# Attention and mixture-of-experts layer: a prologue in another order, with three stack transfers, identity transposes beside the first scores, and maxima turned by transpose

## The chip, the cores and the metric

The kernel runs on one core of one Trainium2 chip. Times are device microseconds (us) of one execution. The five engines are called TensorE (PE), VectorE (DVE), ScalarE (ACT), GpSimd (POOL) and SyncE (SP, which here only issues transfers); ACTq and SPq are the sequencers of ACT and SP issuing a DMA.

## The reference: what is computed

One layer on x of 8 batches of 512 tokens of 128 numbers. Everything is f32.

```python
xn = layernorm(x)                                   # no scale, no bias
# attention, 16 heads of 8
qkv = xn @ qkv_w.T + qkv_b; q, k = rope(q), rope(k)
scores = where(causal, q @ k.T / sqrt(8), -inf)
out1 = softmax(scores) @ v, all heads side by side, @ out_w.T + out_b
# experts: 8, the best 2 of each token
gate = softmax(xn @ gate_w); the two best, shares rescaled to sum 1
out2 = sum over the two of share * (gelu(xn @ w1[e] + b1[e]) @ w2[e] + b2[e])
result = x + out1 + out2
```

## The kernel before, in words

**Groups and periods.** The 16 heads of a batch are four groups of four, so there are 32 groups g. The main loop (`step` of each engine) has one period for each group, and six *pairs* in a period: two heads and one of three chunks of the key or query axis. In period g PE does, pair by pair, the transposed scores T of group g (L1238, into the PSUM tile `st`, three banks used as a ring) and, two periods ahead, the plain scores S of group g + 2 (L1250, into `wk`, two slots). ACT takes the exponential of T (L757) for the product with v (L1294, "weigh"); DVE takes from S the maximum of each row (`maxima`, L900 to L911, negated, into `nm`). T must have the maximum subtracted, and this is done inside the product: q and k lie in `stack`, 32 rows for each head, and some rows of the q side hold the negated maxima against rows of ones on the k side. So the maxima go a long way: PE turns `nm` (128 x 16) to 16 x 128 (L1263, a matmul with the identity), DVE splits it in a high and a low part (`max_rows`, L920 and L922), and SP sends it to memory and back into the rows of `stack_q` (`put_mrows`, L440 and L447). It must land before the first T of its group.

**How q and k get into `stack`.** PE projects (L1314), ACT adds the bias (L671), POOL or DVE rotates (`rope_qk`), DVE (with ACT from batch 2 on) splits each into high and low f32r parts in `halves`, and four transfers per group (`put_pieces`, L416), three from `halves` and one of zeros, put them in place. `halves` may be written again when all four groups' transfers have landed. The rows of ones are set once (POOL, L561).

**The prologue.** Before the loop, the engines normalise x, project and rotate batches 0 and 1, stack batch 0 and do the plain scores and maxima of groups 0 and 1 (`first_scores` on PE, `maxima(0)` and `maxima(1)` on DVE). DVE measures mean and variance of each batch (`measure`), POOL takes the root (`root`, L539), DVE or, for batches 4 to 7, POOL normalises. PE fills its waits with transposes of the identity that nobody reads (`keep_busy`, L1351).

**Routing and experts.** In periods 1 to 5 DVE and POOL work out the routing in small steps beside the attention (`route_beside`). The buffer `xg_dram` of sorted tokens is first cleared by 12 transfers of 384 KB (`clear`, L718), issued by ACT four at a time at the start of periods 0, 1 and 2. POOL scatters the tokens from period 5 on; the 71 blocks of the experts run between batches 3 and 4.

**What sets the order.** All of it is written by hand: each engine runs its own list in order, semaphores join them. A wait on one engine holds back all that is behind it there. Each transfer that SP or ACT issues takes its sequencer 0.4 to 1.4 us here.

## Time and profile before

| | |
|---|---|
| median of 3 runs | 579.27 us (579.06 to 583.04) |
| profiled execution | 583.36 us, span 581.5 us, mean granted TensorE clock 0.949 |
| busy | PE 504.3, DVE 392.4, ACT 338.0, POOL 224.0 us |
| first plain scores (PE L1250) | at 32.80 us |
| first transposed scores (PE L1238), start of period 0 | at 51.05 us |
| starts of periods 1, 2, 3, 4 | 66.49, 80.30, 99.14, 113.55 us |
| starts of periods 5, 6, 7 | 126.60, 138.68, 150.81 us |

A period is read off PE: it starts with a row of L1238 and the form 32x512 that follows the sixth pair. In a row of the timeline the first number is the start, the second the time from the first start to the last end of the merged instructions, and what stands in brackets is the idle time just before, with what ended it. "PEclk" is the granted clock as a share of full speed: 1.00 is 2.4 GHz and 0.50 is 1.2 GHz.

### The profile page before, as it was taken

Reading aid. Unit: us, or ns where it says so; the run is one execution under the profiler, and the core shown is the slowest. Engines: PE = TensorE matmul, PEld = TensorE weight load, DVE = VectorE, ACT = ScalarE, POOL = GpSimd, SP = SyncE. Lnnn points to the kernel's source line nnn. Section 1 sums busy time; section 2 is a strip of 40 time slices with the busy share of each in tenths; the row PEclk is TensorE's granted clock in tenths of the full one; section 3 lists DMA queues with packets and bytes.
Section 4 is the critical chain, followed back from the end, with each engine's and each line's share of the span. In section 5 each row is a group of like instructions: output and inputs, shape, how many; then the busy total and the mean of one; then the engine's idle time right before and its main releaser. Section 6 shows DMA issues by size and latency. Waiting matters only on the chain.

```text
span 581.5 us, 13653 instructions
## 1 busy us (share of the span) xinstructions
PE 504.3 (87%) x4565; PEld 321.5 (55%) x4565; DVE 392.4 (67%) x827; ACT 338.0 (58%) x846; POOL 224.0 (39%) x238
## 2 busy tenths in 40 slices
PE   6867778888888888879999999999978988888886
PEld 4623333334444443459999999996444344444443
DVE  5956655787766767655666656665778778878843
ACT  1301654456666666656666666666765675665673
POOL 4499520058878878300000000000671583343350
PEclk8955995899999999989999999999999999999999
DMA  8270461220363154432222222220312423311121
GB/s 225 45 191 4 122 179 52 65 67 32 102 171 100 62 151 135 167 80 63 67 68 66 65 63 68 67 63 26 87 44 80 104 55 92 111 51 44 27 64 42
DMA packets 57844, 48.96 MB, mean 84 GB/s; under 512 B 8128, under 2 KB 47168, under 8 KB 57664
## 3 DMA queue, kind: packets, MB, share of 16 engines
q1 hardware_dynamic: 42768, 33.20, 20.7%
q0 software_dynamic: 4096, 8.40, 5.1%
q10 hardware_dynamic: 10928, 6.68, 4.1%
q8 instruction: 31, 0.51, 0.4%
q14 instruction: 21, 0.17, 0.1%
HBM read 17.38 MB, written 16.19 MB: 58 GB/s over the span
## 4 chain that ended last, share of the span: by engine, by line
PE 63%; DVE 20%; ACT 5%; issue 5%; SPq 2%; DMA 2%; ACTq 1%; DVEq 1%; POOL 1%; POOLq 0%
PE po L1294 12%; PE st L1238 11%; PE st L1459 11%; PE st L1259 7%; PE wk L1468 5%; PE st L1468 5%; PE wk L1276 4%; DVE nm L900 4%; ACT probs L757 4%; DVE nm L911 4%; DVE nm L905 3%; SPq L416 2%; DVE nm L907 2%; PE wk L1263 2%; PE st L1314 2%
## 5 line engine op out<-in xcount | busy, mean ns | idle before, releaser
L757 ACT ACTIVATE probs<-st 128x384 f32<-128x384 f32 (+1 forms) x384 | 181.0, 523 | 135.7 <-PE st L1259 124.1
L911 DVE TENSOR_REDUCE nm<-wk 128x2 f32<-128x1024 f32 (+2 forms) x129 | 122.6, 953 | 27.5 <-PE wk L1276 26.3
L1238 PE MATMUL st<-stack 32*128 32x512 f32 (+3 forms) x512 | 94.4, 403 | 51.1 <-DVEq L909 21.0
L1238 PEld LDWEIGHTS st<-stack 32*128 32x128 f32 x512 | 45.6, 188 | 139.9 <-ACT probs L757 89.4
L808 ACT ACTIVATE scratch<-st,scratch 128x128 f32<-128x128 f32 x284 | 80.9, 368 | 50.2 <-PE st L1459 50.2
L1250 PE MATMUL wk<-stack 32*128 32x512 f32 (+3 forms) x512 | 94.2, 406 | 8.2 <-ACTq L678 4.2
L572 POOL TENSOR_TENSOR scratch<-scratch,rope_sb 128x512 f32<-128x512 f32 x14 | 17.9, 1276 | 196.1 <-ACT scratch L671 190.3
L1294 PE MATMUL po<-probs,v_sb 128*9 128x512 f32 (+3 forms) x1024 | 88.9, 443 | 0.0
L637 POOL DMA_INDIRECT late<-y_dram,place x64 | 60.7, 949 | 67.7 <-DVE acc L1161 54.7
L1459 PE MATMUL st<-scratch 128*128 128x128 f32 x568 | 80.1, 285 | 4.3 <-ACT scratch L801 3.1
L1459 PEld LDWEIGHTS st<-scratch 128*128 128x128 f32 x568 | 70.6, 195 | 8.1 <-issue 3.5
L630 POOL DMA_INDIRECT xg_dram<-xn_room,place x64 | 62.4, 976 | 18.9 <-issue 18.9
L900 DVE TENSOR_REDUCE nm<-wk 128x2 f32<-128x512 f32 x64 | 44.3, 692 | 35.4 <-PE wk L1276 32.6
L1276 PE MATMUL wk<-maskb,identb 128*128 128x128 bf16 (+1 forms) x384 | 63.3, 249 | 0.0
L1259 PE MATMUL st<-maskt,identb 128*128 128x128 bf16 (+1 forms) x384 | 63.1, 247 | 0.0
L1250 PEld LDWEIGHTS wk<-stack 32*128 32x128 f32 x512 | 45.5, 195 | 11.8 <-DVE nm L911 5.5
L1112 DVE COPY scratch<-xn_room 128x516 f32 x71 | 30.4, 429 | 29.3 <-issue 27.9
L905 DVE TENSOR_REDUCE nm<-wk 128x2 f32<-128x768 f32 x31 | 29.7, 957 | 27.4 <-PE wk L1276 27.4
L1259 PEld LDWEIGHTS st<-maskt,identb 128*128 128x128 bf16 x384 | 22.0, 98 | 36.7 <-issue 29.4
L1116 DVE COPY late<-w_sb 128x640 f32 x71 | 35.0, 494 | 10.0 <-DVE attn L940 0.3
L1468 PE MATMUL st<-late,scratch 128*128 128x128 f32 x288 | 39.0, 280 | 0.4 <-issue 0.4
L1276 PEld LDWEIGHTS wk<-maskb,identb 128*128 128x128 bf16 x384 | 31.3, 100 | 12.0 <-issue 9.7
(136 smaller groups left out, 660.5 us busy)
## 6 DMA issues: line engine op xcount, KB each, us to landing
stack<-halves SPq DMA_DIRECT2D x92, 128.0 KB
xg_dram<-late ACTq DMA_DIRECT2D x12, 384.0 KB, 4.3
late<-xg_dram SPq DMA_DIRECT2D x71, 64.0 KB, 1.8
y_dram<-scratch SPq DMA_DIRECT2D x71, 64.0 KB, 1.6
xn_room<-in_w_dram SPq DMA_DIRECT2D x1, 2064.0 KB, 7.8
acc<-in_x_dram SPq DMA_DIRECT2D x8, 256.0 KB, 5.3
w_sb<-in_w_dram SPq DMA_DIRECT2D x8, 256.0 KB
stack<-zeros SPq DMA_DIRECT2D x28, 64.0 KB
```

The lines of the kernel that those rows point to most:

```text
L630: nc.gpsimd.indirect_dma_start(xg_dram[:, :], bass.IndirectOffsetOnAxis(place[:, c, t:t + 1], 0), xn[:, t, :], None).then_inc(tokens_scatt ...
L757: nc.scalar.activation(probs[i % 2][:, 2 * gp + h, at:at + w], st[:, n % ST_BANKS, 0:w], ACT.Exp, scale=SCALE).then_inc(st_free, 1)
L808: last = nc.scalar.activation(h[k.p][:, c, :], h_ps[k.p][:, c * P:c * P + P], ACT.Gelu, bias=w1_e[k.p][:, F + c:F + c + 1])
L900: nc.vector.tensor_reduce(nm[i % 2][:, 1, g], both, AX.XY, ALU.max, negate=True).then_inc(second_tiles, 1)
L911: nc.vector.tensor_reduce(dst, src, AX.X, ALU.max, negate=True).then_inc(wk_free[w], 1)
L1238: last = nc.tensor.matmul(st[:, (n + h) % ST_BANKS, col:col + width], k[r, i_k, kt * P:kt * P + P], q[r, i_k, kt * P:S], start=piece == 0, ...
L1250: nc.tensor.matmul(out, q[r, i_q, j * P:j * P + P], k[r, i_q, 0:width], start=piece == 0, stop=False, skip_group_check=True)
L1259: nc.tensor.matmul(diag, identb[:, :], mask, start=False, stop=True, skip_group_check=True).then_inc(st_full, 1)
L1276: last = nc.tensor.matmul(diag, identb[:, :], mask, start=False, stop=True, skip_group_check=True)
L1294: last = nc.tensor.matmul(po[32 * g:32 * g + HD + 1, kt * P:S], v_sb[b.n % 2][:, kt, 4 * i + g, :], probs[i % 2][:, g, o:o + w], start=kt ...
L1459: last = nc.tensor.matmul(h_ps[k.p][:, c * P:c * P + P], w1_e[k.p][:, c * P:c * P + P], xgT[k.p][:, :], start=True, stop=True)
L1468: last = nc.tensor.matmul(y_ps[k.p][:, 0:D], h[k.p][:, c, :], w2_e[k.p][:, c * D:c * D + D], start=c == 0, stop=c == FC - 1)
```

## The change

Seven things are changed; no arithmetic on live data is different except that the maxima of periods 0 on are turned by PE's transpose in place of a matmul.

1. **Three transfers in place of four for batches 0 and 1.** DVE sets both `stack_q` to zero as its very first work, and the transfers of zeros are dropped there (`landed` counts 3 x 16 for the first two batches). SP puts all three pieces of group 0 first, then two pieces of groups 1 to 3; ACT puts the third of those, behind two more of its evacuations.
2. **POOL in another order**: the ones in `stack_k` are set at the very start, the root of batch 1 comes straight behind that of batch 0, and the rotation of batch 1 stands before the roots and normalisations of batches 4 to 7.
3. **Keeping PE busy**: 44 identity transposes at the start in place of 24, and four behind each of the 12 pairs of `first_scores`.
4. **Maxima of group 0** go through a ring bank of `st` of their own (`turn_first`, `first_rows`), before the maxima of group 1 and not in the middle of them.
5. **Maxima of all other groups** are turned by `nc.tensor.transpose`, not by a matmul.
6. **Clears** are issued by SP: eight in period 2, two each in periods 3 and 4.
7. Batch 1's split on DVE stands at pairs 0 and 2 of period 0 (was 3 and 5), its transfers are spread over periods 0 and 1, and the split of batch 2 is done whole by DVE. The extra ring entry shifts the banks of `st` by one, and the two PSUM tiles of the experts' output swap.

```diff
-PIECES = 4 * 16
+KEEP = 4
+CLEARS = {2: range(8), 3: range(8, 10), 4: range(10, 12)}
+PIECES = (3 * 16, 4 * 16)
+def landed(batches):
+    return PIECES[0] * min(batches, 2) + PIECES[1] * max(batches - 2, 0)
-RING_PRO = [("QK"[k], h, b) for b in range(2) for k in range(2) for h in range(2)]
+RING_PRO = [("QK"[k], h, b) for b in range(2) for k in range(2) for h in range(2)] + ["ROW"]
-                put_pieces(sp, b.n, i, range(4))
+                put_pieces(sp, b.n, i, range(3 if b.n < 2 else 4))
...
+            sp.wait_ge(q_zeroed, 2)
             sp.wait_ge(split, 2)
-            for i in range(NI):
+            put_pieces(sp, 0, 0, range(3))
+            for i in range(1, NI):
                 put_pieces(sp, 0, i, (0, 1))
             put_mrows(0)
...
-                    if period == 0:
-                        stack(Batch(1), 0)
-                    if period == 1:
-                        for k in range(1, NI):
-                            stack(Batch(1), k)
+                    if period < 2:
+                        stack(Batch(1), 2 * period)
+                        stack(Batch(1), 2 * period + 1)
...
+                    if period in CLEARS:
+                        sp.wait_ge(blank_set, 1)
+                        for k in CLEARS[period]:
+                            clear(CLEAR * k)
...
+            for t in stack_k:
+                nc.gpsimd.memset(t.bitcast(F32), 1.0).then_inc(ones_set, 1)
             root(0)
+            root(1)
...
+            rope_qk(Batch(1), 0)
+            rope_qk(Batch(1), 1)
             for b in range(POOL_NORM, NB):
-                if b == POOL_NORM + 2:
-                    rope_qk(Batch(1), 0)
-                    rope_qk(Batch(1), 1)
                 root(b)
...
-            act.wait_ge(zeros_set, 1)
-            act.wait_ge(ones_set, 2)
-            act.wait_ge(split, 2)
-            for i in range(NI):
-                put_pieces(nc.scalar, 0, i, (2, 3))
             for b in range(2, POOL_NORM):
                 evac_xt(b)
+            act.wait_ge(ones_set, 2)
+            act.wait_ge(q_zeroed, 2)
+            act.wait_ge(split, 2)
+            for i in range(1, NI):
+                put_pieces(nc.scalar, 0, i, (2,))
...
-                    if b.n == 0 and i < 3:
-                        act.wait_ge(blank_set, 1)
-                        for k in range(4 * i, 4 * i + 4):
-                            clear(CLEAR * k)
...
-                    if i in (2, 3) and most:
+                    if i in (2, 3) and most and b.n > 0:
                         split_high(b.plus(2), i - 2)
...
+            for t in stack_q:
+                nc.vector.memset(t.bitcast(F32), 0.0).then_inc(q_zeroed, 1)
             nc.vector.memset(po[:, :], 0.0).then_inc(v_ones_set, 1)
...
+            def first_rows():
+                n = ring("ROW", None, "pro")
+                dve.wait_ge(st_full, n + 1)
+                src = st[0:G * TJ, n % ST_BANKS, 0:P]
+                nc.vector.tensor_copy(mrow[0][:, 0, :], src).then_inc(mrow_high_ready, 1)
+                dve.wait_ge(mrow_high_ready, 1)
+                nc.vector.tensor_tensor(mrow[0][:, 1, :], src, mrow[0][:, 0, :].bitcast(F32),
+                                        ALU.subtract).then_inc(st_free, 1)
...
             for pair in range(PAIRS):
                 maxima(0, None, 0, pair, "pro")
-            measure(6)
-            measure(7)
+            first_rows()
             for pair in range(PAIRS):
-                maxima(1, None, 1, pair, "pro", pair == 1)
-                if pair == 1:
-                    dve.wait_ge(first_reduced, 1)
-                    max_rows(0, ("S", 1, 1), None, "pro")
+                maxima(1, None, 1, pair, "pro")
+                if pair in (2, 4):
+                    measure(5 + pair // 2)
...
-                    last = nc.tensor.matmul(wk[0:G * TJ, w, 0, 3 * P:4 * P], nm[turns % 2][:, :, :].rearrange("p j g -> p (j g)"),
-                                            ident[:, :], start=True, stop=True, skip_group_check=True)
+                    last = nc.tensor.transpose(wk[0:G * TJ, w, 0, 3 * P:4 * P], nm[turns % 2][:, :, :].rearrange("p j g -> p (j g)"),
+                                               ident[:, :])
...
-            keep_busy(24)
+            keep_busy(44)
...
+            def turn_first():
+                n = ring("ROW", None, "pro")
+                pe.wait_ge(st_free, n + 1 - ST_BANKS)
+                pe.wait_ge(nm_done, 1)
+                nc.tensor.matmul(st[0:G * TJ, n % ST_BANKS, 0:P], nm[0][:, :, :].rearrange("p j g -> p (j g)"),
+                                 ident[:, :], start=True, stop=True).then_inc(st_full, 1)
...
                 for pair in range(PAIRS):
-                    scores(g, None, g, pair, "pro", g - 1 if pair == 1 and g > 0 else None)
+                    scores(g, None, g, pair, "pro")
+                    for _ in range(KEEP):
+                        nc.tensor.transpose(st[:, (ring("ROW", None, "pro") + 1) % ST_BANKS, 0:P], ident[:, :], ident[:, :])
+                    if g == 1 and pair == 0:
+                        turn_first()
```

In what follows the rows are of one engine's list, a line number of its own kernel first.

POOL, the start of its list, before:

```order
L533 AFFINE_SELECT ident<-ident 128x128
L539 TENSOR_TENSOR rstd<-rstd,half 128x4
L543 MEMSET maskb 128x256
L546 AFFINE_SELECT maskb<-maskb 128x256
L548 MEMSET maskt 128x256
L550 AFFINE_SELECT maskt<-maskt 128x256
L553 CAST identb<-ident 128x128
L539 TENSOR_TENSOR rstd<-rstd,half 128x4
L555 MEMSET late 128x768
L556 MEMSET zeros 32x512
L558 COPY vb_sb<-qkb_sb 128x128
L539 TENSOR_TENSOR rstd<-rstd,half 128x4
```

and the same place in the change, where the ones in `stack` and both roots now stand ahead of the masks:

```order
L548 AFFINE_SELECT ident<-ident 128x128
L558 MEMSET stack 128x2048 x2
L554 TENSOR_TENSOR rstd<-rstd,half 128x4 x2
L561 MEMSET maskb 128x256
L564 AFFINE_SELECT maskb<-maskb 128x256
L566 MEMSET maskt 128x256
L568 AFFINE_SELECT maskt<-maskt 128x256
```

The ones stood behind the third root before; they are nine instructions further forward now.

DVE, the maxima of groups 0 and 1 in the change (before, the two measurements stood together between the groups, and the split of the maxima, `mrow`, stood behind the second pair of group 1):

```order
L919 TENSOR_REDUCE nm<-wk 128x2 x3
L908 TENSOR_REDUCE nm<-wk 128x2
L915 TENSOR_REDUCE nm<-wk 128x2
L982 CAST mrow<-st 16x128
L984 TENSOR_TENSOR mrow<-st,mrow 16x128
L919 TENSOR_REDUCE nm<-wk 128x2 x2
L908 TENSOR_REDUCE nm<-wk 128x2
L919 TENSOR_REDUCE nm<-wk 128x2
L855 BN_STATS stats<-acc 128x6 x4
```

The split of group 0's maxima reads `st` now and has the whole of group 1 behind it.

PE, in the first scores of the change, around the turn of group 0's maxima (L1402 are the identity transposes, L1392 is `turn_first`):

```order
L1268 MATMUL wk<-stack 128x512 x2
L1294 MATMUL wk<-maskb,identb 128x128 x2
L1402 MATMUL st<-ident 128x128 x4
L1392 MATMUL st<-ident,nm 16x128
L1268 MATMUL wk<-stack 128x384 x2
L1294 MATMUL wk<-maskb,identb 128x128 x2
L1402 MATMUL st<-ident 128x128 x4
```

Before, the scores and their masks followed one another with nothing between, and the turn stood between scores and mask of group 1's second pair.

## Rows read from the trace of the kernel before

**Rows 1.** The page, part 4: shares of the chain that ended last.

```profile
PE 63%; DVE 20%; ACT 5%; issue 5%; SPq 2%; DMA 2%; ACTq 1%; DVEq 1%; POOL 1%; POOLq 0%
```

**Rows 2.** Windows: span, engines' busy us, PEclk, DMA share, GB/s; periods 0, 2, 3, 6.

```profile
51.05:66.49 15.44, 12.21 (x80) 6.71 (x80) 8.51 (x14) 8.93 (x18) 11.10 (x10) 0.76 0.01 4
...
80.30:99.14 18.84, 14.09 (x102) 6.99 (x103) 10.57 (x20) 7.50 (x16) 0.03 (x1) 0.64 0.52 142
99.14:113.55 14.41, 12.59 (x99) 5.89 (x100) 10.87 (x22) 6.79 (x15) 0.00 (x0) 0.76 0.23 55
...
138.68:150.81 12.13, 9.86 (x107) 5.42 (x107) 8.03 (x14) 7.97 (x16) 10.20 (x10) 1.00 0.34 106
```

**Rows 3.** Windows again: busy are PE, PEld, DVE, ACT, POOL in this order.

```profile
24.00:28.60 4.60, 3.10 (x25) 2.58 (x24) 4.50 (x24) 0.17 (x1) 0.74 (x1) 1.00 0.62 119
...
32.80:51.00 18.20, 13.74 (x58) 5.97 (x58) 15.06 (x35) 0.52 (x1) 17.73 (x20) 0.50 0.37 106
...
85.60:99.10 13.50, 10.81 (x75) 5.46 (x73) 7.72 (x15) 5.47 (x12) 0.00 (x0) 0.50 0.33 90
...
256.30:263.10 6.80, 5.53 (x27) 5.54 (x27) 1.75 (x5) 2.73 (x11) 0.00 (x0) 0.50 0.14 40
```

**Rows 4.** Timeline of DVE in the prologue.

```profile
0.92 0.48 DVE L839 MEMSET po<- 128x512 f32 x1 [0.77 <-PEq L1537]
...
11.21 1.76 DVE L858 TENSOR_SCALAR xn_room<-acc,mv,rstd 128x128 f32<-128x128 f32 x4 [1.54 <-POOL rstd L539]
...
15.67 3.31 DVE L868 TENSOR_TENSOR scratch<-scratch,rope_sb 128x512 f32<-128x512 f32 x1
...
20.86 0.68 DVE L868 TENSOR_TENSOR scratch<-scratch,rope_sb 128x512 f32<-128x512 f32 x1
...
23.37 0.69 DVE L886 TENSOR_TENSOR halves<-scratch,halves 128x512 fp32r<-128x512 f32 x1
...
28.93 0.17 DVE L852 TENSOR_SCALAR rstd<-mv 128x4 f32<-128x4 f32 x1
33.95 2.09 DVE L911 TENSOR_REDUCE nm<-wk 128x2 f32<-128x1024 f32 x2 [4.85 <-PE wk L1276]
...
44.04 1.22 DVE L911 TENSOR_REDUCE nm<-wk 128x2 f32<-128x1024 f32 x1
...
52.50 1.22 DVE L911 TENSOR_REDUCE nm<-wk 128x2 f32<-128x1024 f32 x1 [0.91 <-PE wk L1276]
```

**Rows 5.** Timeline of POOL in the prologue.

```profile
10.17 1.01 POOL L539 TENSOR_TENSOR rstd<-rstd,half 128x4 f32<-128x4 f32 x1
...
15.40 3.56 POOL L561 MEMSET stack<- 128x2048 f32 x2
```

**Rows 6.** Timeline of PE in the prologue, to the start of period 0.

```profile
1.56 5.38 PE L1351 MATMUL wk<-ident 128*128 128x128 f32 x24 [1.56 <-POOL ident L533]
...
26.66 1.91 PE L1351 MATMUL wk<-ident 128*128 128x128 f32 x16
32.80 0.80 PE L1250 MATMUL wk<-stack 32*128 32x512 f32 x2 [4.22 <-ACTq L678]
...
51.05 0.80 PE L1238 MATMUL st<-stack 32*128 32x512 f32 x2 [0.52 <-DMA stack<-m_dram]
```

**Rows 7.** Timeline of SP: the maxima of group 0 start for memory.

```profile
46.78 0.35 SPq L440 DMA_DIRECT2D m_dram<-mrow  x1
```

**Rows 8.** Timelines of ACT and of PE in period 2.

```profile
83.48 1.09 ACT L757 ACTIVATE probs<-st 128x512 f32<-128x512 f32 x2 [3.06 <-issue]
...
90.72 0.63 ACT L726 ACTIVATE halves<-scratch 128x512 fp32r<-128x512 f32 x1 [3.35 <-DMA stack<-zeros]
...
84.13 0.44 PE L1238 MATMUL st<-stack 32*128 32x384 f32 x2 [2.02 <-ACT probs L757]
```

**Rows 9.** The turn of the maxima, all of it (source L1263).

```profile
L1263 PE MATMUL wk<-ident,nm x64: 272/282/421, 41.8 to 556.4; 128*16 128x128 f32 x64
```

**Rows 10.** The page, part 6: the clears.

```profile
xg_dram<-late ACTq DMA_DIRECT2D x12, 384.0 KB, 4.3
```

More of the change, by code:

```diff
@@ L257, in block_kernel @@
         first = slot(("S", 0, 0), Batch(EXPERTS_AT))[0]
-        h_ps, y_ps, xT_ps = [st[:, k] for k in range(2)], [st[:, 2], wk[:, 1 - first, 0]], [po, wk[:, 1 - first, 1]]
+        h_ps, y_ps, xT_ps = [st[:, k] for k in range(2)], [wk[:, 1 - first, 0], st[:, 2]], [po, wk[:, 1 - first, 1]]
         xg_dram = nc.dram_tensor("xg_dram", (BLOCKS * P, D), F32, kind="Internal").ap()
@@ L431, in stack @@
                 wait(sp, split, b.at(2 * b.n + 2, 2))
-                wait(sp, stacked[i], b.at(PIECES * b.n, PIECES))
-                put_pieces(sp, b.n, i, range(4))
+                wait(sp, stacked[i], landed(b.n))
+                put_pieces(sp, b.n, i, range(3 if b.n < 2 else 4))
             def put_mrows(g):
@@ L443, in put_mrows @@
                 wait(sp, mrows[i], 32 * n)
-                sp.wait_ge(stacked[i], PIECES * (n + 1))
+                sp.wait_ge(stacked[i], landed(n + 1))
                 for r in range(2):
@@ L559, in _ @@
             root(2)
-            for t in stack_k:
-                nc.gpsimd.memset(t.bitcast(F32), 1.0).then_inc(ones_set, 1)
             root(3)
@@ L724, in split_high @@
                 for p in range(NI):
-                    wait(act, stacked[p], b.at(PIECES * b.n, PIECES))
+                    wait(act, stacked[p], landed(b.n))
                 nc.scalar.activation(high[k], qk[:, k], ACT.Copy).then_inc(high_ready, 1)
@@ L882, in split_qk @@
                 for p in range(NI):
-                    wait(dve, stacked[p], b.at(PIECES * b.n, PIECES))
+                    wait(dve, stacked[p], landed(b.n))
                 nc.vector.tensor_copy(high[k], qk[:, k]).then_inc(high_ready, 1)
@@ L1179, in step @@
                         if pair == 1 and more:
-                            dve.wait_ge(first_reduced, period + 2)
+                            dve.wait_ge(first_reduced, period + 1)
                         if pair == 1 and period + 1 < GROUPS:
                             max_rows(period + 1, ("S", i, 1), b)
-                        if period == 0 and pair in (3, 5):
-                            split_qk(b1, pair // 4)
+                        if period == 0 and pair in (0, 2):
+                            split_qk(b1, pair // 2)
                         if pair == 2 and i in (2, 3) and b.n + 2 < NB:
-                            split_low(b.plus(2), i - 2)
+                            (split_low if b.n > 0 else split_qk)(b.plus(2), i - 2)
                         if pair == 3 and i == 3 and b.n > 0:
```

14 lines of the change are left out of this document (9 added, 5 removed).

## The prediction, made before the changed kernel was run

> **What bounds the kernel now.** I read the chain of waits first: PE carries 63% of it and DVE 20% [rows 1], so over the whole span the time is PE's, with DVE as its partner. Shares hide the places where neither works, so I cut the span into periods and read each window: an undisturbed one, period 6, takes 12.13 us at granted clock 1.00; period 0 takes 15.44 at 0.76, period 2 18.84 at 0.64 and period 3 14.41 at 0.76 [rows 2]. The reader is to see that the excess sits in the first 113 us, and that it has two faces, idle engines and a halved clock. Then I read the prologue's timelines for what comes before period 0.
>
> In the prologue DVE leads up to its splits, which end at 23.37 + 0.69 = 24.06. On the way it loses 1.54 us to POOL's second root, and it stands still from 15.67 to 18.98 [rows 4]: exactly while POOL sets the ones (15.40 to 18.96 [rows 5]). That product takes 0.68 elsewhere. From 24.06 to 32.80 the transfers into `stack` are what PE waits for (idle 4.22), and DVE waits with it (4.85) [rows 4, 6]. Then DVE runs the maxima of two groups until 52.50, with PE at 0.50 of its clock throughout [rows 3, 4]. In period 2 ACT spends 3.06 us issuing clears while PE waits 2.02 for its exponentials, and 3.35 us until batch 1's stack has landed, late behind the clears [rows 8]; right after that idle time the clock is 0.50 for 13.5 us [rows 3].
>
> **The change part by part.** Times are those of the profiled execution, 583.36 us; "to here" is a place's new time.
>
> *Up to the splits.* Two memsets of 128 x 2048 stand first on DVE. `po`'s 512 columns took 0.48 [rows 4], so 8 x 0.48 = 3.84; with `po` and three small ones this ends at about 5.6, when the first x has landed (the table's first busy work of DVE stood there too): cost 0. They run beside POOL's ones, and the trace has no memset of DVE beside one of POOL. Bounds: 0 (POOL does not touch DVE) and +3.6 (DVE stands still for all 3.56 us of them, as at 15.67 [rows 4, 5]). The nearest row is the stall, but its instructions read SBUF and a memset reads nothing; I take 0 and keep 3.6 for the range. Setting the ones early gives back 3.31 - 0.68 and the start of the second product, together 2.1. The second root moves from 10.17 to right behind the first: 1.5. So the splits end near 24.06 - 3.6 = 20.4. The 20 added transposes at the start end before PE's first real work: 5.38/24 = 0.22 us each at half clock or 1.91/16 = 0.12 at full [rows 6] give an end of 8.4 to 11.4 us against about 9.7, so 0, at worst 1.7, of which DVE's slack takes most.
>
> *From the splits to the first maxima.* SP now puts group 0's three pieces first and alone, about 0.8 us of issue each, then 384 KB. At the 119 to 236 GB/s that these transfers reached here that is some 2 us, with 1.4 us from issue to first movement: about 5 us in place of 8.7. DVE itself needs 28.93 + 0.17 - 24.06 = 5.0 us for normalisation and measurement [rows 4]; both end near 25.4, and the first maxima start at 26.1 in place of 33.95. What is late next is DVE, no longer the transfers.
>
> *First scores.* DVE took 52.50 - 33.95 = 18.55 us for two groups [rows 4]. Of this 0.91 was a wait for PE's pair 0 of period 0, which itself waited for the maxima's trip through memory (46.78 to 51.05 [rows 6, 7]); that trip now starts before group 1 and is hidden. About 1.1 us were gaps behind a half-clock PE. The new turn costs DVE a wait of about 0.55. So 17.1 us, and the second pair of period 0 is reached at 26.1 + 17.1 = 43.2 in place of 52.5: **-9.3**. The 48 transposes: at full clock 4 x 0.12 = 0.48 us behind scores of some 0.65, in all about DVE's 1.1 a pair, so hidden; at half clock 4 x 0.22 = 0.9 behind 0.80 of scores [rows 6] and about 0.25 of mask, 1.05, which is not hidden. So it matters whether the clock stays. PE's idle time ahead of the first scores shrinks from 4.22 to under 1 us, and from 24.0 to 28.6 us almost all of PE's work was transposes while the granted clock was 1.00 [rows 3]; I take full clock. The Trainium skill says the opposite of such filling: in "TensorE: Matmul & The Clock Gate", Part 4, transposes do not count as busy for the full clock. The row speaks against it; by that rule the sum would be that of rival B below.
>
> *Period 0* takes 15.44 with the first half at half clock. All in it that PE does is about 10 us at full clock, DVE's about 9.3; from 43.2 I put period 1 at 54.1 in place of 66.49, a further **-3.1**. POOL's normalisations of batches 4 to 7 start later now, behind the rotation, but each still ends before PE turns it.
>
> *Periods 1 to 3.* Period 1: ACT's 2.5 us of issue was covered by PE's gate scores, so 0.2. Period 2: no clears on ACT, no late stack (it goes out in periods 0 and 1), so no idle time and no halved clock. Period 6 is the same work but for the routing, with 10.57 - 8.03 = 2.5 us less on DVE [rows 2]; 13.0 in place of 18.84, **-5.8**. Period 3: 13.2 in place of 14.41, **-1.2**. The half of the split that goes from ACT to DVE, 0.45 us twice, is in these.
>
> *The clears on SP* stand behind the maxima of group 3 and ahead of those of group 4 and of batch 2's stack. Four took ACT's queue 4.3 us from issue to landing, each, overlapping [rows 10]; eight make 3 MB, about 10 to 16 us. The maxima of group 4 are ready 10 us later and wanted 20 us later: hidden, with some 4 us to spare. POOL's scatter starts a few us later relative to the periods; its next customers are over 8 us away.
>
> *The turn of the maxima* is recorded as 64 instructions for 32 turns, two passes of 0.28 us [rows 9], started 0.12 apart. Transposes of f32 are recorded once each. So one pass is saved, 0.12 us, between scores and mask of a pair, where DVE and PE both wait. 31 of them, three quarters on the path: **-2.8**. Bounds 0 and 3.7. The rest (banks shifted, output tiles swapped) costs nothing: same waits, other numbers.
>
> Sum: 9.3 + 3.1 + 0.2 + 5.8 + 1.2 + 2.8 = 22.4, so 583.36 - 22.4 = 561.0 for an execution like the profiled one. That one lies 4.1 above the median of 579.27; its half clock at 256.3 to 263.1 [rows 3], not touched by the change, is about 3 us of it and comes and goes with the clock, I believe. So I forecast **558 us**.
>
> **Rivals.**
> - *A, the forecast*: 558. Chance 0.62.
> - *B, the clock falls ahead of the first scores and transposes do not bring it back.* Each pair is then PE's, 1.05 + 0.9 = 1.95 us; 12 of them and the turn take 24.2 from 24.8, so 49.0 and DVE's last pair, 50.2 in place of 43.2: +7.0, and period 0 keeps its 3.1. Time 568. For it: PE at 13.74 busy of 18.20 us and still 0.50 [rows 3]. Against: 24 transposes alone at 1.56 [rows 6] are followed by full-clock rows. 0.15.
> - *C, DVE's memsets stand still beside POOL's*: +3.6, 561.5. For it the stall at 15.67. 0.12.
> - *D, the clears block SP's queue*, ending slower. If they land one after another at 4.3 us each [rows 10], eight take 34 us; the maxima of group 4 then come 18 us after PE wants them, the next ones 3 more, and an idle PE halves its clock for a stretch like 85.6 to 99.1 [rows 3], 5 us: 558 + 26 = 584. It begins to bite at 2 us a clear and makes the kernel slower at about 3.7. Against: four were through in under 7 us at 33.4. 0.03.
> - *E, the change does less than it says in period 2*: the excess was the 3 MB themselves, which still go out in one burst, and half of 7.0 stays: 561.5. 0.08.
>
> **The numbers.** A is likeliest: 558. The low end takes full price for the turn (0.9), and a shorter period 1 to 3 and prologue (8): 549. The high end takes in B: 569. Outside are D, part of B, and misses of size: 2 in 10. One per cent, 5.8 us, is about what can be told from no change. Faster by over 1% (under 573.5): A, B, C, E nearly whole, 0.94; within 1%: 0.04; slower: 0.02.
>
> **What would show it.** Right: DVE's product behind the measurements takes 0.7 us; the splits end near 20.4; the first scores near 25 with the granted clock at 1.00 through to period 1; period 1 at 54, period 4 near 93.5, 20 us earlier; the turn recorded 32 times. Wrong: DVE's memset over 2.5 us each (C), half clock between 25 and 43 (B), PE waiting for `stack<-m_dram` in period 4 (D), period 2 over 15 us (E). If period 4 starts 20 us earlier and the time is not 20 us less, something behind it (POOL's scatter or the experts) gives it back.

## The result, and the profile of the changed kernel

The change takes **572.04 us** (median of 4 runs, 570.81 to 574.5). The kernel before, run on the same chip, takes 581.15 (579.06 to 583.45). The ratio, taken from the timed rounds, is **0.9861, 95% interval 0.9824 to 0.9897**: 9.1 us faster, where 21 to 22 were forecast, and outside the range of 549 to 569. The profiled execution of the change took 572.01 us with a span of 570.2, to be held against the forecast of 561.0 for such an execution and against 583.36 before.

The shares of the chain that ended last, the change (before: [rows 1]):

```profile
PE 63%; DVE 25%; issue 6%; ACT 5%; DVEq 1%; ACTq 0%
```

ACT's queue, POOL and SP have gone from it and DVE has grown from 20 to 25%: the forecast's direction. How the gain builds up and is lost again shows in the starts of the periods, taken from PE's timelines:

| start of | before | forecast | after | after minus before |
|---|---|---|---|---|
| first maxima | 33.95 | 26.1 | 34.00 | +0.05 |
| second pair of period 0 (maxima) | 52.50 | 43.2 | 51.05 | -1.45 |
| period 1 | 66.49 | 54.1 | 65.81 | -0.68 |
| period 2 | 80.30 | 67.7 | 81.96 | +1.66 |
| period 3 | 99.14 | 80.7 | 94.36 | -4.78 |
| period 4 | 113.55 | 93.5 | 106.84 | -6.71 |
| period 6 | 138.68 | | 131.53 | -7.15 |
| period 7 | 150.81 | | 146.16 | -4.65 |
| period 31 | 562.97 | | 551.69 | -11.28 |

Windows of the change (stretch, us, then busy PE, PEld, DVE, ACT, POOL; PEclk, DMA share, GB/s): the end of the prologue, the first scores, periods 0 to 3, 6 and 8; they answer to [rows 2, 3].

```profile
24.00:28.60 4.60, 1.01 (x8) 0.58 (x6) 4.60 (x4) 0.60 (x1) 4.52 (x4) 1.00 0.78 200
33.25:48.84 15.59, 13.56 (x108) 9.07 (x108) 13.53 (x28) 0.00 (x0) 8.27 (x11) 1.00 0.09 24
48.84:65.81 16.97, 12.32 (x78) 7.21 (x78) 12.61 (x24) 9.09 (x18) 16.87 (x16) 0.72 0.20 49
65.81:81.96 16.15, 14.11 (x117) 6.00 (x118) 6.68 (x11) 8.64 (x17) 7.71 (x7) 0.87 0.21 51
81.96:94.36 12.40, 9.53 (x101) 5.04 (x102) 10.91 (x21) 6.99 (x15) 0.03 (x1) 1.00 0.42 125
94.36:106.84 12.48, 9.47 (x98) 4.73 (x98) 11.22 (x23) 6.49 (x14) 0.00 (x0) 1.00 0.69 193
131.53:146.16 14.63, 11.11 (x105) 5.71 (x106) 10.34 (x14) 7.98 (x16) 12.21 (x12) 0.88 0.29 93
157.26:168.08 10.82, 9.90 (x97) 4.58 (x98) 7.51 (x13) 7.48 (x15) 8.08 (x10) 1.00 0.58 160
```

Periods 2 and 3 did what was forecast (12.40 and 12.48 against 13.0 and 13.2). The first scores ran at full clock (1.00 from 33.25 to 48.84, where it was 0.50 before). The loss lies in three places: before the first scores, in periods 0 and 1 (clock 0.72 and 0.87), and in period 6, which was 12.13 us at 1.00 before. In the first line DVE is busy all of its 4.60 us with four instructions; before it did 24 in that stretch. DVE's timeline of the change (start, us; in brackets the idle time before) says with what:

```profile
3.37 1.76 DVE L846 MEMSET stack<- 128x2048 f32 x1 [0.38 <-issue]
...
14.87 0.69 DVE L876 TENSOR_TENSOR scratch<-scratch,rope_sb 128x512 f32<-128x512 f32 x1 [1.05 <-ACT scratch L685]
...
20.50 0.69 DVE L894 TENSOR_TENSOR halves<-scratch,halves 128x512 fp32r<-128x512 f32 x1
21.11 8.22 DVE L866 TENSOR_SCALAR xn_room<-acc,mv,rstd 128x128 f32<-128x128 f32 x8
...
34.00 2.09 DVE L919 TENSOR_REDUCE nm<-wk 128x2 f32<-128x1024 f32 x2 [1.68 <-PE wk L1294]
...
57.11 1.26 DVE L892 CAST halves<-scratch 128x512 fp32r<-128x512 f32 x1
58.40 1.64 DVE L894 TENSOR_TENSOR halves<-scratch,halves 128x512 fp32r<-128x512 f32 x1
```

and POOL's timeline, at the same two places:

```profile
21.37 1.26 POOL L587 TENSOR_TENSOR scratch<-scratch,rope_sb 128x512 f32<-128x512 f32 x1 [6.23 <-DVE halves L894]
...
27.74 1.26 POOL L590 TENSOR_TENSOR scratch<-scratch 128x512 f32<-128x512 f32 x1
...
55.59 10.48 POOL L609 TENSOR_TENSOR acc<-acc,ob_sb 128x512 f32<-128x512 f32 x8
```

Eight normalisations of DVE that take 2.13 us alone took 8.22, and end (29.33) when POOL's six products and sums for batch 1 end (27.74 + 1.26 = 29.00). PE stands and waits for them; PE's timeline:

```profile
29.39 1.12 PE L1363 MATMUL wk<-ident,xn_room 128*128 128x128 f32 x4 [3.39 <-DVE xn_room L866]
...
51.03 0.44 PE L1256 MATMUL st<-stack 32*128 32x384 f32 x2 [1.36 <-DVEq L917]
...
55.09 0.33 PE L1256 MATMUL st<-stack 32*128 32x128 f32 x2 [1.82 <-DVEq L934]
```

The second and third row are the idle time ahead of the stretch 56.5 to 70.1, in which the clock is at its lower level again (0.50).

### The profile page after: what moved, and what is told of

Same layout as the page of the kernel before. It is cut to its first block, busy times and chain, and to the rows that moved or that the text cites. A ratio compares the mean times of both kernels' runs of the same rounds, so it can differ in the third digit from the quotient of the medians.

```text
span 570.2 us, 13722 instructions
## 1 busy us (share of the span) xinstructions
PE 494.1 (87%) x4602; PEld 324.9 (57%) x4602; DVE 404.2 (71%) x831; ACT 337.6 (59%) x844; POOL 224.9 (39%) x238
## 4 chain that ended last, share of the span: by engine, by line
PE 63%; DVE 25%; issue 6%; ACT 5%; DVEq 1%; ACTq 0%
PE st L1491 11%; PE po L1312 11%; PE st L1256 11%; PE st L1277 7%; PE st L1500 5%; DVE nm L919 5%; PE wk L1500 5%; DVE nm L908 4%; ACT probs L767 4%; PE wk L1294 4%; DVE nm L913 3%; PE st L1332 2%; DVE nm L915 2%; DVE xn_room L866 1%; PE wk L1268 1%
## 5 line engine op out<-in xcount | busy, mean ns | idle before, releaser
L1268 PE MATMUL wk<-stack 32*128 32x512 f32 (+3 forms) x512 | 90.1, 388 | 2.0 <-DVE nm L919 1.9
L1294 PE MATMUL wk<-maskb,identb 128*128 128x128 bf16 (+1 forms) x384 | 60.6, 240 | 0.0
L1130 DVE COPY scratch<-xn_room 128x516 f32 x71 | 30.4, 430 | 29.1 <-issue 26.9
L1268 PEld LDWEIGHTS wk<-stack 32*128 32x128 f32 x512 | 43.3, 185 | 4.3 <-DVE nm L919 2.7
L913 DVE TENSOR_REDUCE nm<-wk 128x2 f32<-128x768 f32 x30 | 28.7, 958 | 17.1 <-PE wk L1294 17.0
L1500 PE MATMUL wk<-late,scratch 128*128 128x128 f32 x288 | 38.9, 279 | 0.4 <-issue 0.4
L1500 PE MATMUL st<-late,scratch 128*128 128x128 f32 x280 | 37.0, 275 | 0.0
```

Of the source, the lines that this page charges most:

```text
L1268: nc.tensor.matmul(out, q[r, i_q, j * P:j * P + P], k[r, i_q, 0:width], start=piece == 0, stop=False, skip_group_check=True)
L1294: last = nc.tensor.matmul(diag, identb[:, :], mask, start=False, stop=True, skip_group_check=True)
L1500: last = nc.tensor.matmul(y_ps[k.p][:, 0:D], h[k.p][:, c, :], w2_e[k.p][:, c * D:c * D + D], start=c == 0, stop=c == FC - 1)
```

## Experiments

Two theories stood at the start. **P**: POOL's rotation of batch 1, moved ahead of batches 4 and 5, stops DVE's normalisations, and that is the miss ahead of the first scores. **K**, its rival: something else holds DVE or PE there, for example the traffic of the transfers (200 GB/s in that window) or the 48 transposes between the first scores. Beside these the other parts were run alone. Each ratio is to runs of the kernel before on the same chip; "under the change" is by medians, and by the intervals such a difference carries 3 to 4 us either way.

**1. POOL's rotation waits for DVE's normalisations** (`e1_pool_after_norm`), the change with one wait:

```diff
+            pool.wait_ge(xn_ready, TJ * POOL_NORM)
             rope_qk(Batch(1), 0)
             rope_qk(Batch(1), 1)
```

> The change, but POOL waits until DVE has normalised batches 2 and 3 before it rotates batch 1. Theory P (DVE's tensor_scalar, which took 8.22 us for eight in place of 2.13, stands still while POOL runs tensor_tensor): the eight take 2.1 us again, the first scores come at 27 to 28 in place of 33.25, everything to period 0 is 5 to 6 us earlier; time 566 to 568 against 572.0, more or less by the 3 us that a stretch of half clock in periods 0 and 1 costs. Rival T (the eight are slow because SP's nine transfers into the stack read and write SBUF beside them, 21.3 to 27.3): they stay at 6 to 8 us and the time stays at 572.

565.27 us (561.29 to 568.06, 4 runs), ratio to before 0.9673 (0.9609 to 0.9737), so 6.8 us under the change. DVE's timeline:

```profile
21.62 2.14 DVE L867 TENSOR_SCALAR xn_room<-acc,mv,rstd 128x128 f32<-128x128 f32 x8
...
27.72 2.08 DVE L920 TENSOR_REDUCE nm<-wk 128x2 f32<-128x1024 f32 x2
```

The transfers are where they were, and DVE takes 2.14 us in place of 8.22; the maxima start 6.3 us earlier, and period 0 does too (42.48 against 48.84). P is shown. The transfers are excluded as the cause: they are issued at 21.80 here and at 21.29 in the change, and move 194 and 202 GB/s from 24 to 28 us, where they moved 195 and 204. The 48 transposes are still in this kernel too. But period 0 stays long and its clock low:

```profile
42.48:59.48 17.00, 12.99 (x79) 7.36 (x79) 11.91 (x24) 9.22 (x18) 16.90 (x16) 0.70 0.20 49
```

**2. The turn alone** (`e2_turn_alone`), the kernel before with

```diff
-                    last = nc.tensor.matmul(wk[0:G * TJ, w, 0, 3 * P:4 * P], nm[turns % 2][:, :, :].rearrange("p j g -> p (j g)"),
-                                            ident[:, :], start=True, stop=True, skip_group_check=True)
+                    last = nc.tensor.transpose(wk[0:G * TJ, w, 0, 3 * P:4 * P], nm[turns % 2][:, :, :].rearrange("p j g -> p (j g)"),
+                                               ident[:, :])
```

> The kernel before with one edit: the maxima are turned by transpose in place of a matmul. Theory P: each period of the loop is 0.31 us shorter (as periods 8 to 23 are between the two traces), some 0.1 in periods 24 to 30; sum 7.5 to 8.5 us, so about 573 against the 581.15 of before. Rival (the prediction's term): one pass of 0.12 us saved, three quarters of it on the path: 2.8 us, 578.

573.81 us (571.13 to 575.93), ratio 0.9827 (0.9769 to 0.9884): 8 us, not 2.8. Period 8 of the kernel before, and of this one:

```profile
162.21:173.35 11.14, 10.22 (x99) 4.60 (x99) 7.51 (x13) 7.48 (x15) 8.50 (x9) 1.00 0.56 156
```

```profile
161.24:172.06 10.82, 9.90 (x99) 4.59 (x99) 7.51 (x13) 7.37 (x15) 8.07 (x10) 1.00 0.57 159
```

PE's busy time in a period falls by 0.32 us and the period by as much. In the trace of the change the turn stands once where it stood twice:

```profile
L1281 PE MATMUL wk<-ident,nm x31: 272/272/273, 51.5 to 544.9; 128*16 128x128 f32 x31
```

From the start of `maskt`'s product to that of `maskb`'s is 0.54 us in a period before (102.83 to 103.37) and 0.23 in the change (121.56 to 121.79). So the matmul form holds PE 0.31 us longer, not the 0.12 between the starts of its two passes.

**3. The clears alone** (`e3_clears_alone`), the kernel before with them on SP in periods 2 to 4:

```diff
-                    if b.n == 0 and i < 3:
-                        act.wait_ge(blank_set, 1)
-                        for k in range(4 * i, 4 * i + 4):
-                            clear(CLEAR * k)
...
+                    if period in CLEARS:
+                        sp.wait_ge(blank_set, 1)
+                        for k in CLEARS[period]:
+                            clear(CLEAR * k)
```

> The kernel before with one edit: SP issues the clears, eight in period 2, two each in periods 3 and 4. Theory P: ACT's 3.1 us of issue at the head of period 2 goes and batch 1's stack is no longer late, so period 2 takes 13 to 14 us in place of 18.8, the clock stays up in period 3; 6 to 8 us less, 573 to 575. Rival: batch 1's transfers are still put late in period 1 by SP, so ACT's wait for the landed stack stays and only 2 us are won, 579.

577.18 us (574.34 to 578.25), ratio 0.9884 (0.9826 to 0.9941). The windows of its periods 1, 2 and 6:

```profile
66.33:81.71 15.38, 14.00 (x118) 5.88 (x119) 7.80 (x13) 8.53 (x16) 7.50 (x6) 0.89 0.26 63
81.71:93.83 12.12, 9.62 (x102) 4.99 (x103) 10.48 (x20) 7.50 (x16) 0.04 (x1) 1.00 0.68 188
131.32:145.98 14.66, 11.43 (x106) 5.72 (x107) 10.06 (x14) 7.97 (x16) 12.26 (x12) 0.88 0.29 93
```

The 6.7 us that period 2 gives (18.84 to 12.12) are there, and 2.1 more in period 3, so theory P holds in the trace. Then 1.6 us are lost in period 1 and 2.5 in period 6, where stretches at half clock have turned up that the kernel before has not there; the time misses the expected 573 to 575 for that.

**4. No transposes between the first scores** (`e4_no_keep`), the change with

```diff
-KEEP = 4
+KEEP = 0
```

> The change without the four identity transposes behind each pair of the first scores. Theory P (they hold the clock): granted clock falls to 0.50 during the first scores, as in the kernel before; DVE's two groups get gaps of 0.45 a pair and period 0 starts 1 to 1.5 us later; time 573 to 574. Rival (the skill's rule that transposes do not hold the clock, or that the scores alone hold it once it is up): clock trace and time unchanged, 572, or better since PE has less to do.

569.44 us (569.11 to 571.18), ratio 0.9774 (0.972 to 0.9827): 2.6 us *faster* than the change. The first scores and periods 0 and 1:

```profile
33.00:49.48 16.48, 12.33 (x59) 5.41 (x58) 13.45 (x28) 0.00 (x0) 7.66 (x10) 0.60 0.05 13
49.48:65.13 15.65, 12.53 (x78) 7.35 (x78) 11.81 (x24) 9.16 (x18) 15.54 (x15) 0.73 0.17 40
65.13:79.29 14.16, 12.12 (x117) 5.60 (x118) 6.68 (x11) 8.42 (x16) 9.07 (x8) 1.00 0.28 69
```

Without them the clock is 0.60 over the first scores, with them 1.00, so the transposes do hold it. But DVE sets the pace there, and half clock costs only 0.9 us (16.48 against 15.59). In the change the clock falls after them, over periods 0 and 1, and without them it has come back by period 1: 14.16 against 16.15. In these two traces the transposes move the slow stretch from a place where PE has slack to one where it has none.

The 2.6 us of the medians are not shown to come from there. Without the transposes the kernel is 2.7 us ahead of the change at the start of period 3 (91.68 against 94.36), but its period 3 has half clock again and takes 14.50 us against 12.48, which leaves 0.7. What it gains for good is period 6, 11.80 us against 14.63.

**5. Bias adds later** (`e5_bias_later`): experiment 1, with POOL's eight bias adds (L609) taken from behind the normalisations to the head of period 1:

```diff
-            pool.wait_ge(ob_ready, 1)
-            for b in range(NB):
...
+            def add_bias():
+                pool.wait_ge(ob_ready, 1)
+                for b in range(NB):
...
+                    if period == 1:
+                        add_bias()
                     if period == 4:
                         find_places()
```

> e1 with one more edit: POOL adds the output bias to x (eight tensor_tensor, 10.5 us) at the head of period 1 and not ahead of period 0's rotation. Theory P (any POOL tensor_tensor stops DVE's operations with two SBUF inputs): DVE's second split of batch 1, 0.53 + 1.64 us in e1, takes 0.43 + 0.69; period 0 is 1 us shorter, less idle time on PE there; 0.5 to 1.5 us less than e1's 565.3, up to 3 if the half clock in period 0 goes too. Rival: the split is short but hidden behind PE, which is at half clock: no difference to e1.

563.12 us (560.5 to 567.9), ratio 0.9699 (0.9629 to 0.977). The second operation of DVE's second split of batch 1, in experiment 1:

```profile
52.07 1.64 DVE L895 TENSOR_TENSOR halves<-scratch,halves 128x512 fp32r<-128x512 f32 x1
```

and the whole split here:

```profile
49.34 0.41 DVE L895 CAST halves<-scratch 128x512 fp32r<-128x512 f32 x1
49.79 0.69 DVE L897 TENSOR_TENSOR halves<-scratch,halves 128x512 fp32r<-128x512 f32 x1
```

The stall is gone, and period 0 is 17.00 us at 0.71 all the same: what DVE saved, PE lost at half clock. Mechanism seen, time not: the intervals of this and of experiment 1 overlap nearly whole.

**6. Splits of batch 1 at pairs 3 and 5** (`e6_split_late`): experiment 1 with

```diff
-                        if period == 0 and pair in (0, 2):
-                            split_qk(b1, pair // 2)
+                        if period == 0 and pair in (3, 5):
+                            split_qk(b1, pair // 4)
```

> e1 with batch 1's split on DVE back at pairs 3 and 5 of period 0. Theory Q (the split at pair 0 holds back the maxima of pair 1 and the rows behind it, PE waits 1.8 us for them in the change's period 0, and the clock falls for it): PE's wait at pair 2 shrinks, period 0 at 15 us in place of 17, 1 to 3 us less than e1. Rival: DVE's sum of work in period 0 is the same and sets its length: same as e1 within 0.5 us, and the later transfers of batch 1 cost nothing.

564.27 us (561.2 to 569.26), ratio 0.9696 (0.9651 to 0.9741), no difference to experiment 1. Its profiled execution, its longest (569.26), shows the stall at its worst; DVE, POOL, PE:

```profile
51.30 6.10 DVE L893 CAST halves<-scratch 128x512 fp32r<-128x512 f32 x1
...
47.27 9.84 POOL L610 TENSOR_TENSOR acc<-acc,ob_sb 128x512 f32<-128x512 f32 x8
...
59.14 0.47 PE L1257 MATMUL st<-stack 32*128 32x128 f32 x2 [6.79 <-DVE nm L920]
```

One cast of 0.43 us stood for 6.10 and ended at 57.40, as POOL's adds did at 57.11. It is the interference of experiment 1 at another place, and period 0 takes 21.11 us (41.05 to 62.16), not the 15 of theory Q. The median shows neither Q's gain nor this loss; whether the other three runs, 4.8 to 8.1 us shorter, met the same stall, no trace shows.

**7. The matmul turn in the change** (`e7_matmul_turn`), the edit of experiment 2 undone:

> The change with the maxima of the loop turned by matmul again, as before. Theory P (the turn is worth 0.31 us a period, 8 us in all, and the rest of the change little, since what it wins is lost to POOL beside DVE and to the clock): 579 to 581 against 572.0 of the change. Rival (the turn's gain overlaps with the others, so that without it most of the gain stays): under 576.

576.65 us (576.15 to 583.27, 10 runs), ratio 0.9953 (0.9917 to 0.9989). This lies between the two theories. Everything but the turn brings 2.7 us by the ratio and 4.6 by the medians; the clears alone (experiment 3) bring 6.7 and 4.8. So beside the clears the rest of the change, the new order of the prologue above all, brought nothing that these runs can tell.

The turn is worth 4.6 us in the change (576.65 less 572.04) against 8 alone. In the change period 6 takes 2.5 of it away (12.12 us here, 14.63 there). But it does so in experiment 2 too (12.13 before, 14.64 with the turn alone); there periods 2 and 3 make up for it, 16.53 and 12.00 us against 18.84 and 14.41, at clocks of 0.90 and 1.00 against 0.64 and 0.76. Both figures so hold the luck of the clock. At full clock in both kernels a period gains 0.31, as period 8 above.

**8. Experiment 1 without the transposes** (`e8_no_keep`):

> e1 without the four transposes behind each pair of the first scores. Theory R (the full clock is worth little during the first scores, where DVE is the bound, and the half clock comes afterwards, in periods 0 and 1, where it costs 3 us; without the transposes it comes early): first scores 0.6 us longer, periods 0 and 1 together 2 to 3 us shorter, time 1.5 to 3 us under e1. Rival: the 2.6 us that e4 won over the change are chance of where the clock falls: within 1 us of e1 either way.

561.41 us (560.67 to 565.68), ratio 0.9682 (0.9625 to 0.9738), 3.9 under experiment 1. First scores, from the first row of PE's on, and period 0:

```profile
25.21:41.69 16.48, 11.77 (x61) 5.31 (x60) 14.49 (x37) 0.00 (x0) 15.26 (x17) 0.65 0.24 59
41.69:57.34 15.65, 11.26 (x78) 6.49 (x78) 12.52 (x24) 9.05 (x18) 15.55 (x15) 0.82 0.17 41
```

As in experiment 4 the slow stretch has moved ahead into the first scores. They take 16.48 us against 15.57 in experiment 1 (26.91 to 42.48), period 0 15.65 against 17.00: 0.4 us are won by the move. The rest of the difference between the two traces lies elsewhere: the first scores start 1.7 us earlier here, and periods 6 and 7 take 11.80 and 11.11 us against 14.23 and 12.59. So theory R's stretches are seen and its time is not.

**9. Transposes in period 0 as well** (`e9_busy_period0`): experiment 1 with three unread transposes behind each pair of period 0:

```diff
+                        if period == 0:
+                            pe.wait_ge(ob_ready, 1)
+                            for _ in range(3):
+                                nc.tensor.transpose(po[:, 0:P], ident[:, :], ident[:, :])
```

> e1 with three unread identity transposes behind each pair of period 0, into the bank po. Theory S (the half clock in periods 0 and 1 comes from PE's idle time in period 0, 4 us in 17): granted clock 1.00 through periods 0 and 1, period 0 at 13.5 to 14.5 us in place of 17.0; 2 to 4 us less than e1. Rival: the 18 transposes, 2.2 us at full clock, are on PE's path and cost as much as they win: no difference.

563.05 us (562.35 to 564.26), ratio 0.97 (0.9661 to 0.9738). Period 0:

```profile
41.05:56.73 15.68, 11.00 (x98) 7.45 (x97) 12.53 (x24) 9.21 (x18) 15.58 (x15) 1.00 0.17 40
```

Period 0 keeps full clock and falls from 17.00 to 15.68 us, and period 1 is 14.18. What is left over 15 us is DVE's, which still has the stalled split of 1.26 + 1.64 us beside the bias adds.

**10. The three edits together** (`e10_three_edits`: the wait of experiment 1, the bias adds of 5, the transposes of 9):

> The change with e1's wait of POOL, e5's later output bias and e9's three transposes behind each pair of period 0. If the losses add up: e9's 563.0 less about 1 us for the split of batch 1 that no longer stands beside POOL, 561 to 562.5, and less scatter between runs than e1, since the clock holds in periods 0 and 1. Rival: the split is hidden once PE is filled with transposes, 563.

**559.51 us** (558.33 to 561.7), ratio 0.9638 (0.9592 to 0.9683), 12.5 under the change. Periods 0 and 6:

```profile
41.05:55.78 14.73, 10.89 (x96) 7.43 (x96) 10.88 (x24) 9.10 (x18) 10.19 (x11) 1.00 0.22 52
...
119.54:134.18 14.64, 11.11 (x107) 5.71 (x107) 10.37 (x14) 7.98 (x16) 12.21 (x12) 0.88 0.33 93
```

Period 1 starts at 55.78, 10.0 us before the change's; 1.7 from the forecast of 54.1.

**11. The same without the transposes in the first scores** (`e14_three_edits_no_keep`):

> As e10, without the four transposes behind each pair of the first scores. Theory R (the full clock is worth 0.6 us in the first scores, and what matters is the clock in periods 0 and 1): the clock falls in the first scores and PE enters period 0 at 0.50, where the transposes of period 0 bring it back after one stretch; same as e10 within 1 us, if anything slower. Rival: the transposes of period 0 at half clock are on PE's path, 2 to 3 us slower than e10.

564.17 us (561.89 to 566.29), ratio 0.9703 (0.965 to 0.9756): 4.7 *slower* than with them, where experiments 4 and 8 were faster without. Period 0:

```profile
41.80:56.71 14.91, 13.40 (x96) 8.83 (x96) 10.85 (x24) 8.98 (x18) 10.17 (x11) 0.80 0.20 47
```

Its half clock lies at 30.7 to 47.8, and again from 71.7, 95.6 and 122.9: periods 2, 3 and 4 are 13.66, 13.41 and 14.61 us in place of 12.37, 12.47 and 12.63. So the worth of these transposes is not a figure of theirs; it depends on what the clock does after them. Why it fell again at 71.7 and 95.6 isn't settled, and with it whether the 4.7 us are the transposes' doing or chance.

**12. A filler in each period** (`e15_fill_each_period`): experiment 10 with five unread transposes behind each period's turn of the output:

```diff
                 last.then_inc(wk_full[bank], 1)
+                for _ in range(5):
+                    nc.tensor.transpose(wk[:, bank, 1, 0:P], ident[:, :], ident[:, :])
```

> e10 with five unread identity transposes behind the turn of the outputs at the end of each period, where PE is idle 0.8 us in the traces. Theory S (half clock anywhere in the loop, as the 3.4 us in period 6 that make it 14.6 in place of 11.8 us, comes from PE's idle time): no half clock from period 0 to the experts and period 6 at 11.8; 2 to 3 us less than e10, or nothing in steady periods where the clock holds anyway. Rival: the transposes delay each period's first pair by 0.1 us or more: 2 to 3 us slower.

**558.75 us** (557.36 to 559.89), ratio 0.9614 (0.9572 to 0.9656), the fastest of all, by 0.8 us over experiment 10, which is inside both intervals. Period 6, and period 29:

```profile
121.04:132.86 11.82, 10.09 (x111) 5.95 (x111) 8.03 (x14) 7.98 (x16) 9.89 (x10) 1.00 0.39 110
...
519.78:529.23 9.45, 8.63 (x99) 4.58 (x100) 8.17 (x16) 6.25 (x13) 3.69 (x4) 1.00 0.21 59
```

Period 6 is 2.8 us shorter. Experiments 4 and 6 to 8 have the short period 6 without a filler, so one trace doesn't show it to be the filler's work; the mean clocks of the four runs, 0.993 to 0.997 against 0.985 to 0.991 in experiment 10, speak for it. The filler takes 0.55 and 0.35 us in periods 29 and 30, the two shortest (8.90 and 8.89 without it, 9.45 and 9.24 with it). The other periods are the same within 0.1 us.

## Why the prediction was wrong, point by point

The sign was right, and rival A was the design's mechanism, but its time was missed by 14 us. In the order of its steps, in the profiled executions:

**Up to the splits: right within 0.8 us.** Forecast 20.4, measured 21.19. DVE's memsets took 1.76 us each and did not stand beside POOL's; the product behind the measurements took 0.69. The missing 0.8 is nearly the 1.05 us that DVE waited for ACT, behind a PE at half clock (0.50 from 12.1 to 15.5). The 20 added transposes cost nothing, as forecast: all 44 end at 8.36, and PE's first real work is at 9.74. The prediction put the first 24 of before "at half clock" from their 0.22 us each; the profile has the granted clock at 1.00 there, so the length of those rows is not explained by it.

**From the splits to the first maxima: the step that failed.** The prediction put it so: "DVE itself needs 28.93 + 0.17 - 24.06 = 5.0 us for normalisation and measurement [rows 4]". That was measured in a kernel in which POOL did not rotate batch 1 beside it. The diff moves `rope_qk(Batch(1), ...)` ahead, and the prediction priced this only as a delay of POOL's own normalisations. DVE needed 11.1 us (21.19 to 32.32), 6.1 of it in the stall; the maxima began at 34.00 in place of 26.1. Of these 7.9 us 0.8 were lost before the splits' end, 6.1 are the stall, and 1.0 is what followed from it: PE had stood for 3.39 us, its clock was 0.50 from 29.1 to 32.6, and its last 16 transposes took 3.02 us where they had taken 1.91. Experiment 1 gives the 6.3 back with one wait. The evidence stood in the prediction: a product of DVE had taken 3.31 us beside POOL's ones [rows 4, 5], and the prediction even said why a memset of DVE should be spared and another operation not. It was then asked of one moved POOL step and not of the next. The row ahead of that product in the trace of before says still more:

```profile
15.59 3.40 DVE L852 TENSOR_SCALAR rstd<-mv 128x4 f32<-128x4 f32 x1
```

This is a `tensor_scalar`, the operation of the normalisations; it takes 0.17 to 0.21 us elsewhere in the prologue of before, and here it ended with the product behind it, when POOL's ones ended. Which of the two was held first the trace doesn't tell, so the stall should not have been read as the product's alone. The Trainium skill, "GPSIMD Engine Reference", section 1 (Specifications), says that GpSimd shares its SBUF interfaces with VectorE and contends with DVE's instructions in a 2-port mode or with two SBUF inputs. The traces agree for the two-input differences of DVE (0.69 to 1.64 us). Its normalisations and casts stood as well; that they run in such a 2-port mode no run here shows. DVE's memsets beside POOL's (1.76 us each) and its maxima, read from PSUM, kept their times (two of 1024 took 2.08 us beside the rotation in experiment 1 and 2.09 in the kernel before).

**First scores: right.** Forecast 17.1 us from the first maxima to the second pair of period 0, measured 51.05 - 34.00 = 17.05. The clock was 1.00 throughout, and experiments 4 and 8 (0.60 and 0.65) show that the transposes are what holds it, against rival B. In "TensorE: Matmul & The Clock Gate", Part 4, the Trainium skill says that transposes don't count as PE's work for the clock; here the measurement decides against it, as it does in experiment 9 for period 0.

**Period 0: wrong by about 4 us, for two causes and a term left out.** Forecast 10.9 us from its second pair to period 1, measured 14.8. "I take full clock" was carried on past the last transposes: PE idled 1.36 and 1.82 us, and the clock was 0.50 from 56.5 to 70.1. And DVE's second split took 2.9 us beside POOL's bias adds instead of 1.1. Experiment 9 takes the first away (17.00 to 15.68), experiment 10 both (14.73). With both away it is still 12.5 us from the second pair to period 1 (43.26 to 55.78), 1.6 more than forecast: the 10.9 was little more than the sum of PE's work, and the waits of PE for DVE in that period, at full clock 1.50 us before the third pair and 0.37 to 0.50 three times after it, were put at nearly nothing.

**Periods 1 to 3.** Period 1 was 16.15 us, against 13.6 forecast. 2.0 of this are the rest of that stretch at half clock; at 1.00 it takes 14.16 in experiment 4 and 14.20 in experiment 10, and what the last 0.6 are stays open. Periods 2 and 3 were 12.40 and 12.48, 0.6 and 0.7 shorter than forecast; experiment 3 shows the same with the clears alone. Period 4 so starts at 106.84, not 93.5: 13.3 us late, of which 7.9 are from before the second pair of period 0, 3.9 from period 0 and 2.5 from period 1, less 1.3 from periods 2 and 3; the last 0.4 is the forecast's own, whose periods add up to 93.9.

**The clears on SP: hidden, right.** Eight are issued from 89.06 to 95.98, the maxima of the next group leave at 98.72 as soon as they are ready, and no row of PE waits for `m_dram`. D and E did not happen, nor C.

**The turn: the mechanism right, the size off.** Forecast 0.12 us a turn, three quarters of it on the path, 2.8 in all; measured 0.31 to 0.32 in a period in which the clock is full (experiment 2), some 7 to 8 us in all. The saving was read from the distance of two starts and not from the distance between the neighbours, which stands in the trace of before: 0.54 us between two mask products that have only the turn between them.

**Behind period 4** the change gains 4.6 us more over the kernel before (6.71 to 11.28). The turn gives 0.3 in each of 18 periods and 0.1 in four; with 0.9 in period 4 and the stretch of the experts together this makes 7.1, less 2.5 in period 6. This loss wasn't forecast. Experiments 2, 3, 5, 9 and 10 have it too, 1 and 11 most of it; 4, 6, 7, 8 and 12 haven't. It has two parts. Rows of DVE and of POOL in the change, then DVE's in experiment 4:

```profile
139.49 3.10 DVE L884 TENSOR_TENSOR halves<-scratch,halves 128x512 fp32r<-128x512 f32 x1
139.52 1.28 POOL L587 TENSOR_TENSOR scratch<-scratch,rope_sb 128x512 f32<-128x512 f32 x1
...
137.35 0.68 DVE L884 TENSOR_TENSOR halves<-scratch,halves 128x512 fp32r<-128x512 f32 x1
```

The half clock (131.5 to 135.0) delays the fourth pair by 1.5 us: it comes 7.67 us after the period's start, against 6.19 in experiment 4. So delayed, DVE's split meets POOL's rotation of a later batch, takes 3.10 us in place of 0.68 (3.19, 3.21 and 3.11 in experiments 2, 5 and 10), and PE waits 1.28 us for the maxima behind it. The rest of the loss is thus the stall of the prologue once more.

So 13.3 us late at period 4, less 2.3 behind it (4.6 gained where 2.3 was forecast), give the 11.0 by which the profiled execution (572.01) misses 561.0. The 3 us between 561.0 and 558 rested on a stretch at half clock in the experts that would come and go; it is in the change's trace too, at 247.6 to 254.4. Experiment 10, which is the change with three of its losses taken away, reaches the splits' end, the first maxima and the second pair of period 0 at 20.29, 26.32 and 43.26, where 20.4, 26.1 and 43.2 were forecast. It runs in 559.51, near the 558 forecast, but this agreement is in part luck: the turn gives some 5 us more than the forecast had, and periods 0, 1 and 6 take 1.6, 0.6 and 2.8 of them.

## What to carry to other kernels

When a diff moves work to another place on POOL, list what DVE does beside it there and look in the trace for the nearest case of the two together: one unmoved POOL instruction beside a DVE instruction on SBUF is enough to price it. Read what an instruction costs from the distance of its neighbours with and without it, not from its own distance to its twin. A filler that holds TensorE's clock may be worth nothing if the work right behind it doesn't keep the clock too: here the slow stretch came when the filler ended, at a place where it cost more. And before a difference of 2 or 3 us between two kernels is put down to an edit, compare their traces period by period: two of the differences here lay mostly 80 us behind the edit.

## What had not been expected of the hardware

- POOL's `tensor_tensor` from SBUF, one after another, held several of DVE's operations on SBUF, some for the whole row of them: eight normalisations 2.13 to 8.22 us, a cast 0.43 to 6.10, a difference 0.69 to 3.10. Not each time: a cast took 0.53 beside the bias adds in experiment 1. Beside POOL's `tensor_scalar` (L596, 51.95 to 55.61 in the change) DVE's cast and difference took 0.47 and 0.69 us; it was POOL that lost, 3.66 us for four where the batch before took 3.12. The rotation did not stop DVE's statistics: in experiment 1 they ran beside it at their 0.86 us for four.
- One kernel's runs spread by more than usual, with the mean granted clock: experiment 1 took 561.29, 564.09, 566.46 and 568.06 us at 0.988, 0.979, 0.965 and 0.964. So the 1 or 2 us between experiments 1, 5 and 6 can't be read as effects of their edits.
- A stretch at half clock appears or not in period 6 (14.6 or 11.8 to 12.1 us), also between kernels that differ only in the prologue, some 80 us ahead of it (the change and experiment 4). What sets this was not found; five transposes behind each period may have done it in experiment 12.
